# Relation scores from one-hot products during the mean, and 32 instead of 28 gathered tiles in the second sum

**Profiler page.** One profiled execution on the slowest core, in us unless ns is written; L12 is line 12 of the kernel. 1 busy time (PEld: TensorE's weight loads), 2 busy tenths in 40 slices (PEclk: granted clock), 3 DMA queues, 4 the chain that ended last, 5 costly groups with the idle time before them and its releaser, 6 DMA issues.

```text
span 9950.9 us, 178573 instructions
## 1 busy us (share of the span) xinstructions
PE 7719.4 (78%) x39865; PEld 6095.3 (61%) x39865; DVE 7983.3 (80%) x24833; ACT 5947.5 (60%) x18344; POOL 6965.0 (70%) x7476
## 2 busy tenths in 40 slices
PE   4444445555799999888899999888888888849888
PEld 4333444444477777777677777666666666637665
DVE  7767666666888887999867778788888888899999
ACT  6777777777977773111100016687888888846665
POOL 0377777777188887777678877566666666649995
PEclk6555565556899999999899999855565555567776
DMA  2222222222688888778766652322222222210000
GB/s 52 52 54 54 53 52 53 53 53 59 222 244 238 238 236 274 286 282 285 248 239 228 227 202 61 81 50 49 50 50 49 49 50 49 49 27 1 1 1 27
DMA packets 530133, 1151.52 MB, mean 116 GB/s; under 512 B 147134, under 2 KB 398210, under 8 KB 508750
## 3 DMA queue, kind: packets, MB, share of 16 engines
q0 software_dynamic: 241872, 477.23, 19.9%
q10 hardware_dynamic: 22752, 517.02, 13.2%
q1 hardware_dynamic: 264478, 145.85, 5.5%
HBM read 886.72 MB, written 259.31 MB: 115 GB/s over the span
## 4 chain that ended last, share of the span: by engine, by line
POOL 26%; DVE 23%; PE 20%; issue 14%; ACT 12%; DVEq 2%; DMA 2%; SPq 1%; ACTq 0%; POOLq 0%
POOL onehot L2198 10%; POOL step_data L1756 7%; PE bank L1426 6%; POOL step_data L1462 5%; POOL gather_ring L1462 4%; ACT bank_tile L1188 3%; PE bank_tile L2055 3%; PE bank L1052 2%; DVE keys L1112 2%; ACT onehot L1041 2%; DVE keys L1121 2%; DVE keys L1484 2%; ACT onehot L1039 2%; PE bank_tile L2065 2%; DVE step_small L2029 2%
## 5 line engine op out<-in xcount | busy, mean ns | idle before, releaser
L1027 POOL DMA_INDIRECT gather_ring<-mean_rows,step_data x1660 | 1597.2, 962 | 744.1 <-issue 320.6
L1052 PE MATMUL bank<-gather_ring,onehot 128*128 128x130 f32 x3320 | 949.3, 450 | 1128.7 <-DVE arena L1085 950.8
L1426 PE MATMUL bank<-arena 128*128 128x384 bf16 x8526 | 1634.7, 331 | 30.6 <-DMA arena<-split_out 26.3
L1426 PE MATMUL bank<-arena,keys 128*128 128x384 bf16 x8526 | 1621.7, 330 | 11.2 <-DMA arena<-split_im 11.2
L1052 PEld LDWEIGHTS bank<-gather_ring,onehot 128*128 128x128 f32 x3320 | 792.8, 301 | 1279.4 <-issue 1038.6
L1426 PEld LDWEIGHTS bank<-arena 128*128 128x128 bf16 x8526 | 1180.0, 139 | 294.8 <-issue 54.2
L1426 PEld LDWEIGHTS bank<-arena,keys 128*128 128x128 bf16 x8526 | 1177.4, 138 | 268.4 <-issue 32.1
L1756 POOL DMA_INDIRECT step_data<-next_rows,window_idx x896 | 1045.1, 1166 | 349.1 <-issue 264.2
L1462 POOL DMA_INDIRECT step_data<-hidden,window_idx x888 | 1066.5, 1201 | 300.7 <-issue 265.2
L1979 POOL DMA_INDIRECT gather_ring<-attention_rows,step_data x834 | 786.8, 943 | 435.2 <-PE bank_tile L2055 220.2
L1979 POOL DMA_INDIRECT keys<-attention_rows,step_data x826 | 779.3, 943 | 385.5 <-PE bank_tile L2055 226.5
(11 more groups left out here) (350 smaller groups left out, 20240.2 us busy)
## 6 DMA issues: line engine op xcount, KB each, us to landing
keys<-count_rows ACTq DMA_DIRECT2D x50, 3136.0 KB
arena<-count_rows ACTq DMA_DIRECT2D x50, 3136.0 KB
count_rows<-arena ACTq DMA_DIRECT2D x26, 3136.0 KB
count_rows<-keys ACTq DMA_DIRECT2D x26, 3136.0 KB, 11.0
gather_ring<-mean_rows,step_data POOLq DMA_INDIRECT x1660
step_data<-next_rows,window_idx POOLq DMA_INDIRECT x896
step_data<-hidden,window_idx POOLq DMA_INDIRECT x888
gather_ring<-attention_rows,step_data POOLq DMA_INDIRECT x834
```

The source lines that it names most:

```text
L1027: e.indirect_dma_start(ring_at(rings.slot(name, i), SUM_COLS, SUMS - 1), None, rows, bass.IndirectOffsetOnAxis(src_idx[:, i:i + 1], 0), bo ...
L1052: e.matmul(pass_bank[i % N_SUM_BANKS][:, 0:SUMS], onehot[:, i % STEP_SLOTS, :], ring_at(rings.slot(name, i), SUM_COLS, SUMS), start=True, ...
L1426: m = e.matmul(pass_bank[n % 2][:, 0:SPLIT_COLS], counts[t % 2][:, :, h], split[:, h, :], start=(h == 0), stop=(h == NODE_TILES - 1))
```

**Timings so far.**

| | before |
|---|---|
| median of 3 runs | 9959.3 us (9956.29 to 9964.48) |
| the profiled execution | 9952.69 us |
| its span | 9950.9 us |
| granted TensorE clock, mean | 0.744 |
| PE busy | 7719.4 us (78%) |
| VectorE busy | 7983.3 us (80%) |
| ScalarE busy | 5947.5 us (60%) |
| GpSimd busy | 6965.0 us (70%) |

**Computes.**

```python
# layer 0: mean of x over incoming edges, then W, relu, + x
# layer 1: two complex layers; each sums h over the 32 neighbours of a node (nbrs comes from a sort of all edges)
for k in range(deg):
    out = out + w[1 + k] * h[nbrs[:, k]]
# layer 2: attention over edges, R = 200 relation types
a = hs @ Ws.T + h[dst] @ Wd.T + emb_rel[etype] @ Wr.T
e = leaky_relu((a @ attn_fc2_w.T)[:, 0], 0.01)        # so each edge needs the scalar rel_score[etype]
m = segment_max(e, dst); w = exp(e - m[dst]); alpha = w / segment_sum(w, dst)[dst]
agg = segment_sum(alpha[:, None] * hs, dst)
# layer 3: two graph convolutions over the same edges
```

**Change tried.** Each edge type is split into a low part (type // 8, 25 values) and a high part (type % 8). For each of the 128 lanes of edges, TensorE multiplies a one-hot of the high part (8 x 13 = 104 partitions) by a table of relation scores in three bf16 pieces, with 325 columns; VectorE multiplies the sums by a one-hot of the low part and reduces them. This runs in the mean, ahead of the sort, in the PSUM banks that the sort uses afterwards. The scores are saved to DRAM and loaded again in the second sum. The 200 passes over all edges disappear from the two windows. Apart from that SECOND goes from 28 to 32, so that the second sum gathers 32 tiles and builds 14.

```diff
-SECOND = 28
+SECOND = 32
 DENSE2 = NODE_TILES - SECOND
 BUILT = DENSE2 - DENSE
...
-EARLY_RELATIONS = 70
-STAGE_COST, SHORT_COST, TURN_COST, RESCALE_COST = 66, 15, 8, 24
+REL_HIGHS = 8
+REL_LOWS = RELATIONS // REL_HIGHS
+REL_PARTS = REL_HIGHS * STEP_GROUPS
+REL_COLS = REL_LOWS * STEP_GROUPS
+REL_ROWS = 4
+STAGE_COST, SHORT_COST, TURN_COST, RESCALE_COST, REL_COST = 66, 15, 8, 24, 22
...
-SIDE_COSTS = [SHORT_COST] * EVO_STAGES + [
+SIDE_COSTS = [SHORT_COST] * 10 + [REL_COST] * (P + 2) + [
     {"stage": STAGE_COST, "turn": TURN_COST, "rescale": RESCALE_COST}[row[0]] for row in SORT] + [
...
+    def rel_vector(e):
...
+        e.wait_ge(rel_landed, 32 * REL_HIGHS)
...
+        for r in range(P + 1):
+            if r < P:
+                c, at = divmod(r, REL_ROWS)
+                if at == 0:
+                    e.wait_ge(type_landed[c % REL_ROW_SLOTS], 16 * (c // REL_ROW_SLOTS + 1))
+                if r >= 2:
+                    e.wait_ge(rel_summed, r - 1)
+                    e.wait_ge(rel_scored, 2 * r - 3)
+                e.tensor_scalar(rel_hot[r % 2][0:REL_PARTS, :],
+                                rel_rows[c % REL_ROW_SLOTS][0:REL_PARTS, at * P:(at + 1) * P],
+                                rel_high[0:REL_PARTS, 0:1], None, ALU.is_equal).then_inc(rel_hots)
+                e.tensor_tensor(
+                    rel_low[r % 2],
+                    low_digits[:, r, :].rearrange("p (g o) -> p g o", o=1).to_broadcast([P, STEP_GROUPS, REL_LOWS]),
+                    iota_half[:, 0:REL_LOWS].rearrange("p (o w) -> p o w", o=1).to_broadcast([P, STEP_GROUPS, REL_LOWS]),
+                    ALU.is_equal).then_inc(rel_hots)
+            if r:
+                i = r - 1
+                e.wait_ge(rel_summed, r)
+                e.wait_ge(rel_hots, 2 * r)
+                if i:
+                    e.wait_ge(rel_scored, 2 * i)
+                e.tensor_tensor(rel_product, rel_sums[i % 4], rel_low[i % 2].rearrange("p g w -> p (g w)"),
+                                ALU.mult).then_inc(rel_scored)
+                e.wait_ge(rel_scored, 2 * i + 1)
+                e.tensor_reduce(scores[:, i, :], rel_product.rearrange("p (g w) -> p g w", w=REL_LOWS), AX.X,
+                                ALU.add).then_inc(rel_scored)
+            yield
+
+    def rel_tensor(e):
+        yield
+        yield
+        e.wait_ge(rel_digits.sem, mark["rel_pieces"])
+        for r in range(P):
+            e.wait_ge(rel_hots, 2 * r + 1)
+            if r >= 4:
+                e.wait_ge(rel_scored, 2 * r - 7)
+            for k in range(PIECES):
+                m = e.matmul(rel_sums[r % 4], rel_hot[r % 2][0:REL_PARTS, :], rel_pieces[k][0:REL_PARTS, :],
+                             start=(k == 0), stop=(k == PIECES - 1))
+            m.then_inc(rel_summed)
+            yield
...
     def sort_scalar(e):
+        e.wait_ge(rel_scored, 2 * P)
...
-        for r in range(RELATIONS):
-            own().tensor_scalar(picked, edge_type[:, 0:STEPS], float(r), rel_score[:, r:r + 1], ALU.is_equal,
-                                ALU.mult).then_inc(n.sem, n.up())
-            own().tensor_tensor(edge_score, edge_score, picked, ALU.add).then_inc(n.sem, n.up())
-            yield
...
     def window2_sync(e):
...
+        e.wait_ge(built, ROUND)
+        e.dma_start(edge_score, score_rows[:, 0:STEPS]).then_inc(entries_back, 16)
...
-        weave_timed(sum_vector(e, "mean", 0, regs), itertools.chain(evo_vector(e), sort_vector(e)), STEPS, SIDE_COSTS)
+        weave(sum_vector(e, "mean", 0, regs), itertools.chain(evo_vector(e), rel_vector(e), sort_vector(e)), STEPS, SIDE_COSTS)
...
-        relations = rel_vector(e)
-        weave(first_vector(e), itertools.islice(relations, EARLY_RELATIONS), 2 * ROUND + HOT_AHEAD, EARLY_RELATIONS,
-              ROUND + HOT_AHEAD + GROUPS)
-        weave(window2_vector(e), relations, ROUND - 2 * HOT_AHEAD, RELATIONS - EARLY_RELATIONS)
+        for _ in first_vector(e):
+            pass
+        for _ in window2_vector(e):
+            pass
```

More of the change, by code:

```diff
@@ L86 @@
 END_SPACING, END_HOPS, END2_HOPS = 12, 44, 16
-EARLY_RELATIONS = 70
-STAGE_COST, SHORT_COST, TURN_COST, RESCALE_COST = 66, 15, 8, 24
+REL_HIGHS = 8
[3 more added lines that the diff above has]
+REL_ROWS = 4
+REL_LOADS = P // REL_ROWS
+REL_ROOM = 164
+REL_ROW_SLOTS = 2
+STAGE_COST, SHORT_COST, TURN_COST, RESCALE_COST, REL_COST = 66, 15, 8, 24, 22
 DRAWN = 7
@@ L121, in landed, with weave @@
         return self.sems[s], 16 * (self.base[name][s] + sum(self.sizes[name][s:i + 1:self.slots[name]]))
[L124 to L138, removed]
+def weave(main, side, main_total, costs):
     total, spent, at = sum(costs), 0, 0
@@ L217 @@
 SORT, SORTED, SORT_DONE, SORT_TURNS = sort_table()
-EVO_STAGES = 10
-SIDE_COSTS = [SHORT_COST] * EVO_STAGES + [
+SIDE_COSTS = [SHORT_COST] * 10 + [REL_COST] * (P + 2) + [
     {"stage": STAGE_COST, "turn": TURN_COST, "rescale": RESCALE_COST}[row[0]] for row in SORT] + [
@@ L299, in program @@
     edge_type = sb("edge_type", [P, STEP_COLS], BF16)
+    rel_part = sb("rel_part", [P, REL_HIGHS])
     gather_ring = sb("gather_ring", [P, GATHER_WORDS])
@@ L358, in program @@
     step_rows = scratch_table("step_rows", (P, 3 * STEP_COLS), F32)
+    type_rows = scratch_table("type_rows", (REL_PARTS, P, P), BF16)
+    score_rows = scratch_table("score_rows", (P, STEP_COLS), F32)
     def tile_rows(t, n=P):
@@ L408, in program @@
     edge_score = keys[0][:, 0:STEPS]
-    picked = window_idx[:, DEG * GATHERED:DEG * GATHERED + STEPS].bitcast(F32)
+    type_staged = window_idx[:, 0:STEP_COLS // 2].bitcast(BF16)
+    type_int = window_idx[:, STEP_COLS // 2:3 * STEP_COLS // 2].bitcast(I32)
+    made_score = window_idx[:, STEP_COLS // 2:3 * STEP_COLS // 2].bitcast(F32)
+    rel_block = window_idx[:, 3 * STEP_COLS // 2:3 * STEP_COLS // 2 + REL_COLS].bitcast(F32)
+    rel_product = window_idx[:, 0:REL_COLS].bitcast(F32)
+    wide_room, turned_room, narrow_room = (t_[:, :, :].rearrange("p s c -> p (s c)")
+                                           for t_ in (wide_few, turned_few, narrow_few))
+    low_digits = edge_type[:, :].rearrange("p (r g) -> p r g", g=STEP_GROUPS)
+    rel_low = [wide_room[:, i * REL_ROOM:(i + 1) * REL_ROOM].bitcast(BF16)[:, 0:REL_COLS].rearrange(
+        "p (g w) -> p g w", w=REL_LOWS) for i in range(2)]
+    rel_hot = [wide_room[:, 2 * REL_ROOM + i * P // 2:2 * REL_ROOM + (i + 1) * P // 2].bitcast(BF16) for i in range(2)]
+    rel_sums = [tile_bank[i][:, 0:REL_COLS] for i in range(4)]
+    rel_rows = [turned_room[:, i * REL_ROWS * P // 2:(i + 1) * REL_ROWS * P // 2].bitcast(BF16) for i in range(REL_ROW_SLOTS)]
+    rel_pieces = [turned_room[:, REL_ROW_SLOTS * REL_ROWS * P // 2 + i * REL_ROOM:REL_ROW_SLOTS * REL_ROWS * P // 2 + (i + 1) * REL_ROOM].bitcast(
+        BF16)[:, 0:REL_COLS] for i in range(PIECES)]
+    rel_table = narrow_room[:, 0:REL_LOWS]
+    rel_high = narrow_room[:, REL_LOWS:REL_LOWS + 1]
+    rel_mask = narrow_room[:, REL_LOWS + 1:REL_LOWS + 1 + STEP_GROUPS]
     edge_coef, edge_norm = edge_score, window_idx[:, 0:STEPS].bitcast(F32)
@@ L487, in program @@
     batch_added = sem("gathered_batch_added")
-    rel_steps = Tally(sem("relation_score_steps"))
+    rel_digits = Tally(sem("relation_digit_steps"))
+    rel_landed = sem("relation_tables_landed")
+    type_landed = [sem(f"type_rows_landed{i}") for i in range(REL_ROW_SLOTS)]
+    rel_hots = sem("relation_onehots")
+    rel_summed = sem("relation_products")
+    rel_scored = sem("relation_score_steps")
     hist_high = sem("source_high_onehots")
@@ L801, in prep_vector_program @@
                                 ALU.subtract).then_inc(n.sem, n.up())
-            own().tensor_copy(edge_rows_f[s][:, 2 * P:], edge_rows_sb[s][:, 2 * P:]).then_inc(n.sem, n.up())
+            own().tensor_copy(type_staged[:, g * P:(g + 1) * P], edge_rows_sb[s][:, 2 * P:]).then_inc(n.sem, n.up())
             mark["edges_read", g] = n.n
             e.wait_ge(prep_products, pe_edges(g, 2))
-            for k, to in enumerate((src_idx, dst_local, edge_type)):
+            for k, to in enumerate((src_idx, dst_local)):
                 own().tensor_copy(to[:, g * P:(g + 1) * P],
                                   tile_bank[2 + s][:, k * P:(k + 1) * P]).then_inc(n.sem, n.up())
+            own().tensor_copy(low_digits[:, :, g],
+                              tile_bank[2 + s][:, 2 * P:2 * P + P // 2].bitcast(BF16)).then_inc(n.sem, n.up())
             mark["edges_made", g] = n.n
@@ L850, in prep_tensor_program @@
             e.wait_ge(prep_vector.sem, mark["edges_read", g])
-            for k in range(3):
+            for k in range(2):
                 e.transpose(tile_bank[2 + s][:, k * P:(k + 1) * P], edge_rows_f[s][:, k * P:(k + 1) * P],
                             ident[:, :]).then_inc(made)
+            e.transpose(tile_bank[2 + s][:, 2 * P:2 * P + P // 2].bitcast(BF16), type_staged[:, g * P:(g + 1) * P],
+                        ident_half[:, :]).then_inc(made)
             if g >= 1:
```

(84 more changed lines are left out.)

**Effect.** The kernel needs nearly the same time, 0.39% less.

The changed kernel takes 9926.26 us (median of 8 runs, 9916.09 to 9933.08) against 9963.47 us for the kernel before on the same chips (8 runs): a ratio of 0.9961, 95% interval 0.9951 to 0.9972. It is faster by 0.4%. The profiled execution has a span of 9919.8 us, where the one before had 9950.9.

The account below looks back on a forecast made before the run. It took VectorE to bound the mean, GpSimd close behind, and both to share the windows' limit. 9959 + 250 - 60 + 20 = 10169 us, set to 10130 as the gathers' gain may be larger; range 9930 to 10300.

Parts of the forecast that it names:

- The second sum, forecast +20 us: Second sum: 1,024 gathers at 1.35 us take 1,380 us against 1,345 before; nothing won, perhaps 20 us lost.
- the strongest way to the other side: Both windows: wide VectorE passes slow gathers, which fall to 1.2 us; mean grows only 180 us; 9900 us, no separate chance.
- The first window, forecast -60 us: First window: VectorE shared the limit with GpSimd, TensorE leaves 11% at most; 60 us back over its 1,100 us.
- The mean, forecast +250 us: Mean: about 130 relation rows, 220 to 290 us, plus 25 us for digits and tables, less about 30 us.
- A row's cost: Mean: one relation row, four small VectorE operations and one wait on itself, takes 1.7 to 2.2 us.
- what comes back: Mean: fewer sum steps beside each sort stage return part of the slack, about 30 us.
- VectorE's in-order program sets the pace of the mean: Mean: VectorE, busy 173.65 of 250 us, otherwise mostly waits in its own chain; GpSimd close behind, 188.49 us busy.
- 32 tiles instead of 28: Second sum: four built tiles go and 128 gathers come, with nothing won there.
- the four built tiles: Second sum: four built tiles go, about 23.6 us of TensorE each, 94 us.

**Why the prediction was wrong.**

The forecast was 10130 us, slower by 1.7%, and the kernel became faster by 0.4%: the direction was wrong. The main cause of the outcome is that the 200 pairs of wide VectorE passes cost 235 us where they stood (without them the kernel before took 9720.30 us instead of 9955.28), and the same scores made in the mean cost 164 us (the changed kernel with 28 gathered tiles: 9884.39 us). The move gains 71 us, and the 32 gathered tiles that came with it take about half of that back (9926.26 us against 9963.47, ratio 0.9961).

**The second sum, forecast +20 us, measured -81 us: the step that failed.** I gave a gather 1.35 us without the passes. It became 0.95 us plus 0.30 us of issue, and 1,024 of them took 1,293 us. That the wide passes slow the gathers was in the forecast only as the strongest way to the other side, and this is what happened. With the passes replaced by reductions of the same length (1882 + 1100 ns), VectorE was as busy as before, yet a gather fell from 1166 to 954 ns and the second sum from 1399.1 to 1320.8 us. Taking them out wholly gave 1281.7 us. So of the 117 us that the passes cost in the second sum, 78 us came from how they hold up the gathers and 39 us from VectorE's time. DMA traffic is not what slowed them: in the first window, from 4250 to 4500 us of the traces before and after, the DMA share rose from 0.79 to 0.87 while a gather fell from 1.09 us (195.75 us over 179) to 0.95 us (189.65 us over 199). A timeline of a few microseconds would have pointed there beforehand: in the kernel before, from 5000 to 5900 us, the 193 gathers that started while either of the two passes ran took 1.35 to 2.74 us, most of them ending 0.81 us after the pass, and the 284 that met no pass took 0.94 us.

The Trainium skill, in "SBUF — State Buffer", section "Who interferes with whom", has VectorE and GpSimd share one pair of ports as an exclusive lock, taken by `tensor_scalar` in its two-port modes and, for reads, by any VectorE instruction with two SBUF inputs, while `tensor_reduce` never contends. The trace agrees on which instructions hold up a gather: gathers were stretched beside the `tensor_scalar` and beside the `tensor_tensor` of two SBUF inputs, and stayed at 954 ns beside reductions. The same section infers that a `tensor_tensor` spares the writing of descriptors; here a gather that began during that pass took 1.62 us and ended 0.81 us behind it, so the measurement decides, and an indirect gather is held up by it. The pass was not held up in turn: all 68 gathers that had begun during the first pass ended while the second one ran, and the second one took 1.89 us every time.

**The first window, forecast -60 us, measured -112 us.** That VectorE was at its limit there was right: with reductions, which leave VectorE's load, the window got only 7.5 us shorter, although its 1,472 gathers took 1662.7 us of GpSimd instead of 1758.1, as GpSimd then waited 116.2 us for VectorE's sums instead of 12.6. Leaving the passes out gave 115 us. The size was off by the same step as in the second sum: I let GpSimd, with gathers as slow as before, cap the gain. They took 1660.0 us in the changed kernel, and GpSimd still issued them almost without a wait, 199 in 250 us, with TensorE busy 241.54 us of the 250. Which of these two limits the window now is not shown.

**The mean, forecast +250 us, measured +157 us.** A row's cost was sized well (1.75 us of operations, and 0.24 us of waits). The term that was mis-sized is what comes back, which I put at about 30 us. With the same steps set aside but empty, the mean grew by 117 us: 332 us for the steps, 201 us back from a sort with fewer sum steps beside each stage. Nearly three quarters of the mean's growth is this shift of steps, and relation work in them adds only 40 us (2480.7 against 2440.7 us), as in these turns GpSimd's 1.25 us a gather sets the pace: from 500 to 750 us it made 201 gathers beside empty turns and 194 beside the relation work, with VectorE 68.62 and 189.43 us busy. The forecast said that VectorE's in-order program sets the pace of the mean, with GpSimd close behind. It was GpSimd that ran at its pace: in the kernel before, the 1,660 gathers started within 2110.0 us, 1.27 us apart, where a gather that waits for nothing takes 1.25 us. With fewer steps beside each sort stage GpSimd slows to 184 gathers in 250 us, 1.36 us each, as the sort sets the pace there now; so a step taken away gives back about 0.7 us (201 us over 280 steps), not the 0.1 us that 30 us would make.

**32 tiles instead of 28** were counted within the second sum as nothing won. They lose: +109 us with the passes in place (10064.31 against 9955.28), and 36 us of the second sum without them (1318.3 against 1282.2), where VectorE waits 270.2 us for gathered batches and at 28 tiles waits for none. The forecast put the four built tiles at 94 us of TensorE, from a size that no row shows; with 28 tiles TensorE was busy for 1252 us with 7,730 matmuls, and the 520 fewer are 84 us at that rate. They are no gain where GpSimd's gathers end last.

**What to carry to other kernels.**

Before work is moved off an engine, look at single instructions of the other engines that run beside it: the same 2.98 us of VectorE cost 117 us of the second sum as two wide passes and 39 us as reductions. In a woven program the cost of a side job is first the main steps set aside for it, and these can be priced with empty turns. A split between two engines should be retimed after each change of speed on either side; here 1,024 gathers at 1.25 us came to 1,280 us, as long as the whole second sum took with 896 of them (1282.2 us).

**What was not expected of the hardware.**

An indirect gather of 128 rows takes about 0.95 us of GpSimd's time at a DMA share of 0.22 (median 945 ns in the changed kernel's mean) as well as of 0.88 (median 948 to 949 ns in the second round of its first window), but in the second sum of the kernel before, with the wide passes, single ones took up to 2.74 us, and 3.02 us in two other runs. It is not stretched by `tensor_reduce` over 1,660 contiguous fp32 elements. Nor is it stretched by the sort's `tensor_tensor` with one input in PSUM, beside which the mean's gathers kept their time: from 1000 to 1500 us of the kernel before, 164 of them began beside such an instruction and took 0.94 us on average, 0.96 us at most.

A gather that adds its rows to what lies at its destination costs GpSimd more. In the first window's first round, groups of four that copy and four that add take turns; in the changed kernel from 3299 to 3345 us the copying ones took 0.95 to 1.07 us and the adding ones 1.54 to 1.60 us.
